# First attention: the band's mask of even heads is added by VectorE while it takes the row maximum, that of odd heads by a TensorE product as before

## The chip, the cores and the metric

The kernel runs on one core of one Trainium2 chip. The metric is the device time of one execution in microseconds (us), from the runs that were timed; the median before the change is 1633.51 us. A profiled execution gives the spans and durations below. An engine is called by its name: TensorE (PE in the profile; PEld is its weight load), VectorE (DVE), ScalarE (ACT), GpSimd (POOL), SyncE (SP, which issues transfers).

## The reference, cut to what matters

One decoder layer for 16 batches of 256 tokens with 256 features: a banded self-attention, a second attention over 77 context rows and the 256 tokens, and a mixture of eight experts of which two are used per token, each followed by a layer normalisation of the sum with its input. The change lies in the first attention. It has 16 heads of 16 features:

```
qkv = (x @ Wqkv).reshape(b, n, 3, H, HD)          # b 16, n 256, H 16, HD 16
attn = jnp.einsum('bhqd,bhkd->bhqk', q, k) * SCALE
mask = band_mask(n, W)                            # |i - j| <= 8
attn = jnp.where(mask[None, None], attn, jnp.float32(-1000000000.0))
attn = jax.nn.softmax(attn, axis=-1)
out = jnp.einsum('bhqk,bhkd->bhqd', attn, v)
...
x = _layernorm(x + _L0_attn_ref(x, L0_attn_Wqkv, L0_attn_Wproj, L0_attn_bproj), axis=-1)
```

## The kernel before, in words

Four stages follow each other: the first attention, the second attention, the experts and a closing normalisation. The first attention lies between about 36 and 425 us of the span.

In it, each of the 16 batches goes through a software pipeline, and each engine runs its own program; semaphores tie them. For one batch the first attention does this. TensorE makes the q and k features (`own_features`, b = 0 and 1) and the values (`own_values`) into the PSUM bank `a`; ScalarE takes the high bf16 part of q and k (line 627, `own`) and VectorE the rest (line 750, `own_res`), and only then may TensorE write the bank again. GpSimd splits the rest into two more bf16 planes (lines 902 and 903), and SyncE moves the planes to the rows of `qs` and `ks`.

A head is then worked twice. First come scores with queries on the partitions, for the row maximum alone: `maximum` of TensorE writes 128 x 272 numbers into one of two banks `sm` (even heads into bank 0, odd heads into bank 1). Of the 272 columns, 136 belong to each half of the tokens, since a block of 128 queries sees a window of 136 keys only. Three products do it: line 430 multiplies the identity with the mask table (0 in the band, -1e30 outside) and opens the accumulation, and the two products of line 433 add the scores. VectorE's `maximum` (line 757) reduces the 272 columns to the two negated maxima of each partition, in one instruction. TensorE may write head n only when VectorE has read head n - 2. When all 16 heads of a batch are reduced, GpSimd splits the maxima into three bf16 planes (from line 923), TensorE transposes them (line 484), ScalarE copies them (line 651) and SyncE puts them as three more rows into `qs`, against three rows of ones in `ks`. The second product (`scores`, lines 447 and 450) is transposed, has the maximum subtracted by these rows, and goes through ScalarE's exponential (line 644).

The order of the work is written out by hand. In a turn of the loop, TensorE runs the eight pairs of `scores` of batch s and puts the heads of `maximum` of batch s + 1 between them, all 16 by the fifth pair; also the features and values of later batches, and, from batch s - 1, the projection (line 494), the transpose of the normalised rows (line 506) and the projections q, k and v of the second attention. The features b = 1 (behind the second pair) wait for VectorE's line 750 of b = 0. VectorE has a list `due`: a piece with number m comes behind the first m heads of `maximum`. So the sum of line 792 and its statistics come behind heads 0 and 1, the `own_res` of b = 0 behind head 3, that of b = 1 behind head 5, the steps of `refine` (lines 815 to 825) between heads 5 and 7, `low_x` (line 830, which TensorE's q projection waits for) behind head 12, and the rest behind head 15.

The heads are told below by their number: head 2 is the third of the batch.

Of the kernel before, what the change touches and what calls it, by code (L numbers as in the profile page):

```python
# [7 lines left out]
B, N, C, H, D = 16, 256, 256, 16, 16  # L8
NCTX = 77
BAND = 8  # L10
P = 128
TT = N // P
KT = C // P
WIN = P + BAND
W0 = [0, N - WIN]
NK = N + NCTX
# [23 lines left out]
ROWS = 6 * D  # L40
# [9 lines left out]
IDENT, UPPER, MASK, EXPERT, LEVEL, LOWER, TILE, REGION, TOKEN, NOWHERE, NCONST = [sum(SIZES[:i]) for i in range(11)]  # L50
# [41 lines left out]
def alone(eng):  # L92

    eng.nop(nofuse=True)  # L94
# [54 lines left out]
def first_attention(nc, hbm, kept):  # L149
# [4 lines left out]
    ALU, ACT, AX = mybir.AluOpType, mybir.ActivationFunctionType, mybir.AxisListType  # L154
    ctx = ExitStack()
    with ctx:
        def sb(name, shape, dt=fp32):
            return ctx.enter_context(nc.sbuf_tensor("b_" + name, shape, dt))

        def sem(name):  # L160
            return ctx.enter_context(nc.semaphore("b_" + name))

        def bank(name):
            return ctx.enter_context(nc.psum_tensor("b_" + name, [P, 512], fp32))

        qs, ks, va, resid = (kept[n] for n in ("qs", "ks", "va", "resid"))
        const, identb, maskb, eps = kept["const"], kept["identb"], kept["maskb"], kept["eps"]
# [16 lines left out]
        cres = sb("cres", [P, KT * NCTX])  # L184
        cplanes = sb("cplanes", [P, 2, 3, KT * NCTX], bf16)
        pm = sb("pm", [P, 2, HU, TT * WIN])
        nm = sb("nm", [P, 2, H, TT])
        nmr = sb("nmr", [P, 2, TT, H])
        nmp = sb("nmp", [P, 2, TT, 3, H], bf16)
# [19 lines left out]
        sm_bank = [bank(f"sm{i}") for i in range(2)]  # L209
# [14 lines left out]
        sm_filled, sm_drained = sem("sm_filled"), sem("sm_drained")  # L224
# [14 lines left out]
        def batch(s):  # L239
            return Step(s, s % 2, s // 2, s, s)  # L240
# [132 lines left out]
        def _(pe):  # L373
# [49 lines left out]
            def maximum(st, n):  # L423

                if n % (H // HALVES) == 0:
                    pe.wait_ge(qk_loaded[st.par][n // (H // HALVES)], (st.half + 1) * 12 * 16)
                if st.since(1) or n >= 2:
                    pe.wait_ge(sm_drained, st.s * H + (n - 1))
                out = sm_bank[n % 2]
                nc.tensor.matmul(out[:, 0:TT * WIN], identb[:], maskb[:], start=True, stop=False,  # L430
                                 skip_group_check=True)
                for t in range(TT):
                    last = nc.tensor.matmul(  # L433
                        out[:, t * WIN:(t + 1) * WIN], qs[0:ROWS, st.par, n, t * P:(t + 1) * P],
                        ks[0:ROWS, st.par, n, W0[t]:W0[t] + WIN], start=False, stop=(t == TT - 1),
                        skip_group_check=True)
                last.then_inc(sm_filled, 1)

# [91 lines left out]
            for n in range(H):  # L530
                maximum(first, n)
            turn_maxima(first)

            def step(st):
# [3 lines left out]
                def more_maxima():  # L538
                    nonlocal n
                    if n < H and st.before(B - 1):  # L540
                        maximum(nxt, n)
                    n += 1
# [43 lines left out]
            last = batch(B - 1)  # L586
# [146 lines left out]
        def _(dve):  # L733
# [19 lines left out]
            def maximum(st, n):  # L753
                if n == 0 and st.since(2):
                    dve.wait_ge(nmp_ready, st.s - 1)
                dve.wait_ge(sm_filled, st.s * H + (n + 1))
                nc.vector.reduce_max(nm[:, st.par, n], sm_bank[n % 2][:, 0:TT * WIN].rearrange(  # L757
                    "p (t n) -> p t n", t=TT), AX.X, negate=True).then_inc(sm_drained, 1)

            def turn_out(st, g):  # L760
                dve.wait_ge(pv_filled, st.s * UNITS + (g + 1))
# [88 lines left out]
            for i in range(2 * TT):  # L850
                last = nc.vector.tensor_copy(kept["iota4"][:, i], const[:, EXPERT:EXPERT + NE])
# [3 lines left out]
            for n in range(H):  # L855
                maximum(batch(0), n)
# [22 lines left out]
            last = batch(B - 1)  # L879
# [9 lines left out]
        @block.gpsimd  # L889
        def _(pool):  # L890
            chain = Chain(pool, pool_seq)
            for at, value, done in ((ks[ROWS:ROWS + 3], 1.0, None), (va[:, :, :, C:], 1.0, None),
                                    (kept["onesb"][:], 1.0, None), (eps[:], EPS, None), (kept["count"][:], 0.0, ks_set)):
                chain.link(nc.gpsimd.memset(at, value))
            pool.nop(nofuse=True).then_inc(ks_set, 1)
# [69 lines left out]
def second_attention(nc, hbm, kept):  # L965
# [4 lines left out]
    ALU, ACT, AX = mybir.AluOpType, mybir.ActivationFunctionType, mybir.AxisListType  # L970
    x_out, wide, tiles, chunks, sms = hbm["x2"], TT * N, H * TT, TT + 1, 3
    ctx = ExitStack()
    with ctx:
        def sb(name, shape, dt=fp32):
            return ctx.enter_context(nc.sbuf_tensor("c_" + name, shape, dt))

        def sem(name):
            return ctx.enter_context(nc.semaphore("c_" + name))

        def bank(name):  # L980
            return ctx.enter_context(nc.psum_tensor("c_" + name, [P, 512], fp32))

        qs, ks, va = kept["qs"], kept["ks"], kept["va"]
# [3 lines left out]
        nm = sb("nm", [P, 2, H, TT])  # L987
# [17 lines left out]
        const, identb, maskb, eps = kept["const"], kept["identb"], kept["maskb"], kept["eps"]  # L1005
# [26 lines left out]
        sm_bank = [bank(f"sm{i}") for i in range(sms)]  # L1032
# [6 lines left out]
        sm_filled, sm_drained = sem("sm_filled"), sem("sm_drained")  # L1039
# [352 lines left out]
        def _(dve):  # L1392
            chain = Chain(dve, dve_seq)

            def maximum(st, n):
                if n == 0 and st.since(2):
                    dve.wait_ge(nmp_ready, st.s - 1)
                dve.wait_ge(sm_filled, st.s * tiles + (n + 1))
                nc.vector.reduce_max(nm[:, st.par, n // TT, n % TT:n % TT + 1], sm_bank[n % sms][:, 0:NK], AX.X,  # L1399
                                     negate=True).then_inc(sm_drained, 1)  # L1400

            def turn_out(st, g):
                dve.wait_ge(pv_filled, st.s * UNITS + (g + 1))
# [161 lines left out]
            for n in range(tiles):  # L1565
                maximum(first, n)
            for n in range(AHEAD):
                maximum(Step(1, 1, 0, 1, 1), n)
# [24 lines left out]
            last = Step(B - 1, 1, B // 2 - 1, B - 1, B - 1)  # L1593
# [448 lines left out]
def program(nc, hbm):  # L2042
# [12 lines left out]
    with ExitStack() as ctx:  # L2055
# [31 lines left out]
        for which, parts in (("1", HALVES), ("2", len(PARTS))):  # L2087
            kept["qk_loaded" + which] = [[ctx.enter_context(nc.semaphore(f"qk{which}_loaded{a}{b}"))
                                          for b in range(parts)] for a in range(2)]
        kept["rest_loaded2"] = [ctx.enter_context(nc.semaphore(f"rest2_loaded{a}")) for a in range(2)]  # L2090
        first_attention(nc, hbm, kept)
        second_attention(nc, hbm, kept)
        first.close()
# [83 lines left out]
```

## Time and profile before

| what | before |
|---|---|
| median of 3 runs | 1633.51 us (1627.91 to 1643.95) |
| the profiled execution's own time | 1635.12 us |
| its span | 1633.3 us |
| TensorE busy, share of the span | 1446.7 us, 89% |
| VectorE busy | 1087.6 us, 67% |
| ScalarE busy | 830.2 us, 51% |
| GpSimd busy | 930.7 us, 57% |
| mask products, line 430 | 256 in 16 batches |
| maxima, line 757 | 256, 107.5 us busy |

The busy time of an engine counts the time in which at least one of its instructions runs. Matmuls are pipelined: one that is shown with 0.28 us may start 0.12 us behind the one before it, so what a matmul costs the engine is the distance of starts and not its duration. The same holds to a smaller degree for VectorE, where an instruction is seen to start some 0.08 us before the one in front of it ends. In a timeline row, the bracket is the engine's idle time before the row and what ended it.

### The profile page before, as it was taken

What the parts mean: (1) busy time and instruction counts of PE and PEld (TensorE: products, weight loads), DVE (VectorE), ACT (ScalarE), POOL (GpSimd) and SP (SyncE); (2) the same over time, 40 slices, a digit from 0 to 9 for tenths busy, and PEclk for the clock granted to TensorE, in tenths of its full rate; (3) what the DMA queues carried; (4) which work ended last, traced back from release to release, by engine and by line L of the source; (5) the groups of instructions that cost most, each with busy time, mean ns of one, the idle gap of its engine ahead of it and who ended that gap; (6) DMA issues with size and microseconds to landing.
All of it is one profiled execution on the core that took longest, in us unless ns stands there. A gap on an engine that the chain in (4) does not pass through costs nothing. (4 is left out here: it accounts for less than half of the span.)

```text
span 1633.3 us, 40115 instructions
## 1 busy us (share of the span) xinstructions
PE 1446.7 (89%) x12956; PEld 1218.9 (75%) x12956; DVE 1087.6 (67%) x2511; ACT 830.2 (51%) x1599; POOL 930.7 (57%) x1170
## 2 busy tenths in 40 slices
PE   4699999999859899999894799999999999999990
PEld 3577777777625555555553799999999999999990
DVE  3476776666558788788884666766756756657654
ACT  2244444444416566566563555555555555555545
POOL 4234434444210323323334689899899899889980
PEclk9999999999969999899997799999999999999995
DMA  6255665655733554354433565675665765665645
GB/s 170 68 132 135 148 156 125 160 138 129 189 82 101 179 151 145 101 143 139 117 105 110 187 225 196 217 232 181 225 225 184 243 204 194 243 193 180 202 107 212
DMA packets 193577, 268.30 MB, mean 164 GB/s; under 512 B 36112, under 2 KB 164320, under 8 KB 178528
## 3 DMA queue, kind: packets, MB, share of 16 engines
q1 hardware_dynamic: 177360, 246.23, 48.7%
q0 software_dynamic: 14304, 18.75, 5.6%
q10 hardware_dynamic: 1840, 2.41, 0.6%
q8 instruction: 39, 0.64, 0.2%
q14 instruction: 34, 0.28, 0.1%
HBM read 188.70 MB, written 52.65 MB: 148 GB/s over the span
## 5 line engine op out<-in xcount | busy, mean ns | idle before, releaser
L1399 DVE TENSOR_REDUCE c_nm<-c_sm 128x1 f32<-128x333 f32 x512 | 236.1, 488 | 32.6 <-PE c_sm L1143 30.1
L1927 POOL TENSOR_TENSOR e_wd<-wd_raw,e_wd 128x512 fp32r<-128x512 f32 x156 | 241.9, 1550 | 12.7
L1872 DVE TENSOR_TENSOR e_h<-e_u,e_silu 128x512 f32<-128x512 f32 x156 | 106.2, 681 | 207.5 <-PE e_u L1782 207.4
L1852 DVE TENSOR_TENSOR gu_lo<-gu_raw,gu_hi 128x1024 fp32r<-128x1024 f32 x156 | 195.8, 1256 | 32.3 <-ACT gu_hi L1810 32.2
L1810 ACT CAST gu_hi<-gu_raw 128x1024 fp32r<-128x1024 f32 x156 | 163.5, 1049 | 79.5 <-PE e_u L1782 55.0
L1329 ACT ACTIVATE c_pm<-c_st 128x512 f32<-128x512 f32 x256 | 138.7, 594 | 103.1 <-PE c_st L1156 102.8
L1143 PE MATMUL c_sm<-ks,qs 96*128 96x333 bf16 x512 | 162.9, 330 | 28.5 <-DVE c_nm L1399 10.9
L1913 POOL DMA_INDIRECT scratch_sum<-e_y,e_home x78 | 157.0, 2012 | 41.2 <-issue 25.7
L1795 PE MATMUL e_y<-e_wd,e_h_hi 128*128 128x256 f32 x624 | 178.9, 287 | 0.2 <-POOL e_wd L1927 0.2
L1780 PE MATMUL e_g<-e_x_hi,gu_hi 128*128 128x256 f32 x624 | 175.1, 281 | 4.0 <-DVE e_h L1872 2.6
L1797 PE MATMUL e_y<-e_wd,e_h_lo 128*128 128x256 f32 x624 | 176.3, 283 | 0.0
L1796 PE MATMUL e_y<-e_wd,e_h_hi 128*128 128x256 f32 x624 | 175.6, 281 | 0.0
L1781 PE MATMUL e_g<-e_x_lo,gu_hi 128*128 128x256 f32 x624 | 174.8, 280 | 0.0
L1782 PE MATMUL e_g<-e_x_hi,gu_lo 128*128 128x256 f32 x624 | 174.7, 280 | 0.0
L1782 PE MATMUL e_u<-e_x_hi,gu_lo 128*128 128x256 f32 x624 | 174.7, 280 | 0.0
L1781 PE MATMUL e_u<-e_x_lo,gu_hi 128*128 128x256 f32 x624 | 174.6, 280 | 0.0
L1780 PE MATMUL e_u<-e_x_hi,gu_hi 128*128 128x256 f32 x624 | 174.6, 280 | 0.0
L757 DVE TENSOR_REDUCE b_nm<-b_sm 128x2 f32<-128x272 f32 x256 | 107.5, 433 | 73.5 <-PE b_sm L433 71.0
L1877 DVE TENSOR_TENSOR e_h_lo<-e_h,e_h_hi 128x512 fp32r<-128x512 f32 x156 | 151.8, 973 | 2.8 <-ACT e_h_hi L1833 2.8
L1143 PEld LDWEIGHTS c_sm<-ks,qs 96*128 96x128 bf16 x512 | 50.2, 101 | 106.2 <-DVE c_nm L1399 67.4
L1833 ACT CAST e_h_hi<-e_h 128x512 fp32r<-128x512 f32 x156 | 96.7, 620 | 64.4 <-DVE e_h L1872 64.4
L1926 POOL CAST e_wd<-wd_raw 128x512 fp32r<-128x512 f32 x156 | 125.7, 806 | 5.1 <-DMA wd_raw<-in_wd 4.9
(208 smaller groups left out, 4097.7 us busy)
## 6 DMA issues: line engine op xcount, KB each, us to landing
gu_raw<-in_wg SPq DMA_DIRECT2D x39, 1024.0 KB, 6.4
gu_raw<-in_wu SPq DMA_DIRECT2D x39, 1024.0 KB, 9.1
wd_raw<-in_wd SPq DMA_DIRECT2D x39, 1024.0 KB, 4.7
qs<-b_own SPq DMA_DIRECT2D x192, 64.0 KB, 2.4
ks<-b_own SPq DMA_DIRECT2D x192, 64.0 KB, 2.8
e_xs<-scratch_xs SPq DMA_DIRECT2D x39, 260.0 KB, 8.1
scratch_q<-b_planes SPq DMA_DIRECT2D x16, 384.0 KB, 2.9
scratch_k<-b_planes SPq DMA_DIRECT2D x16, 384.0 KB, 4.9
```

Of the source, the lines that this page charges most:

```text
L1143: last = nc.tensor.matmul(out[:, 0:NK], qs[0:ROWS, st.par, h, t * P:(t + 1) * P], ks[0:ROWS, st.par, h, 0:NK], start=True, stop=True)
L1399: nc.vector.reduce_max(nm[:, st.par, n // TT, n % TT:n % TT + 1], sm_bank[n % sms][:, 0:NK], AX.X, negate=True).then_inc(sm_drained, 1)
L1780: nc.tensor.matmul(out, hi, x_hi[:, k], start=(k == 0), stop=False)
L1781: nc.tensor.matmul(out, hi, x_lo[:, k], start=False, stop=False)
L1782: last = nc.tensor.matmul(out, lo, x_hi[:, k], start=False, stop=(k == KT - 1))
L1795: nc.tensor.matmul(out, hi, wd[:, st.par, m, 0], start=(m == 0), stop=False)
L1796: nc.tensor.matmul(out, hi, wd[:, st.par, m, 1], start=False, stop=False)
L1797: last = nc.tensor.matmul(out, lo, wd[:, st.par, m, 0], start=False, stop=(m == FM - 1))
L1810: nc.scalar.copy(gu_hi[:, :, :, cut], gu_raw[:, st.par, :, :, cut]).then_inc(gu_high, 1)
L1852: nc.vector.tensor_tensor(gu_lo[:, :, :, cut], gu_raw[:, st.par, :, :, cut], gu_hi[:, :, :, cut], ALU.subtract).then_inc(gu_split, 1)
L1913: pool.indirect_dma_start(out=hbm["sum"], out_offset=bass.IndirectOffsetOnAxis(ap=home[:, st.par, t:t + 1], axis=0), in_=y[:, st.par, t], ...
L1927: nc.gpsimd.tensor_tensor(wd[:, st.par, cut, 1], wd_raw[:, cut], wd[:, st.par, cut, 0], ALU.subtract).then_inc(wd_split, 1)
```

## The change

For even heads TensorE no longer multiplies the identity with the mask table: the two score products each open and close their own half of the bank. VectorE adds the fp32 mask table to each half of 136 columns and takes its maximum in the same instruction (`tensor_tensor_reduce`), with the sum written to a new SBUF tile `masked`. That is one such instruction for each half, and each has a second one behind it that writes its maximum out. The wait for the filled bank stands on an empty instruction in front (`alone`). Odd heads stay as they were. Since the new instruction gives the maximum and not its negative, the negation is dropped for odd heads and in the second attention too, and the three rows of `ks` hold -1 in place of 1.

```diff
@@ TensorE, maximum of the first attention
-                nc.tensor.matmul(out[:, 0:TT * WIN], identb[:], maskb[:], start=True, stop=False,
-                                 skip_group_check=True)
+                if n % 2:
+                    nc.tensor.matmul(out[:, 0:TT * WIN], identb[:], maskb[:], start=True, stop=False,
+                                     skip_group_check=True)
                 for t in range(TT):
                     last = nc.tensor.matmul(
                         out[:, t * WIN:(t + 1) * WIN], qs[0:ROWS, st.par, n, t * P:(t + 1) * P],
-                        ks[0:ROWS, st.par, n, W0[t]:W0[t] + WIN], start=False, stop=(t == TT - 1),
+                        ks[0:ROWS, st.par, n, W0[t]:W0[t] + WIN], start=(n % 2 == 0), stop=(n % 2 == 0 or t == TT - 1),
                         skip_group_check=True)
@@ VectorE, maximum of the first attention
-                nc.vector.reduce_max(nm[:, st.par, n], sm_bank[n % 2][:, 0:TT * WIN].rearrange(
-                    "p (t n) -> p t n", t=TT), AX.X, negate=True).then_inc(sm_drained, 1)
+                if n % 2:
+                    nc.vector.reduce_max(nm[:, st.par, n], sm_bank[1][:, 0:TT * WIN].rearrange(
+                        "p (t n) -> p t n", t=TT), AX.X).then_inc(sm_drained, 1)
+                else:
+                    alone(dve)
+                    for t in range(TT):
+                        last = nc.vector.tensor_tensor_reduce(
+                            masked[:, n // 2 % 2, t], sm_bank[0][:, t * WIN:(t + 1) * WIN],
+                            const[:, MASK + t * WIN:MASK + (t + 1) * WIN], 1.0, -3.0e38, ALU.add, ALU.max,
+                            nm[:, st.par, n, t:t + 1])
+                    last.then_inc(sm_drained, 1)
@@ GpSimd, the rows of ks
-            for at, value, done in ((ks[ROWS:ROWS + 3], 1.0, None), (va[:, :, :, C:], 1.0, None),
+            for at, value, done in ((ks[ROWS:ROWS + 3], -1.0, None), (va[:, :, :, C:], 1.0, None),
@@ VectorE, maximum of the second attention
-                nc.vector.reduce_max(nm[:, st.par, n // TT, n % TT:n % TT + 1], sm_bank[n % sms][:, 0:NK], AX.X,
-                                     negate=True).then_inc(sm_drained, 1)
+                nc.vector.reduce_max(nm[:, st.par, n // TT, n % TT:n % TT + 1], sm_bank[n % sms][:, 0:NK], AX.X).then_inc(sm_drained, 1)
```

VectorE's program in the middle of a loop turn, from behind line 750 of b = 1 to `low_x`, in the kernel before. `b_sm0` and `b_sm1` are the banks of even and odd heads.

```order
L815 TENSOR_TENSOR b_newton<-b_rstd 128x2 [waits b_rstd_ready]
L757 TENSOR_REDUCE b_nm<-b_sm0 128x2 [waits b_sm_filled]
L819 SCALAR_TENSOR_TENSOR b_newton<-b_mv,b_newton 128x2 [waits b_dve_seq]
L757 TENSOR_REDUCE b_nm<-b_sm1 128x2 [waits b_sm_filled]
L821 TENSOR_SCALAR b_newton<-b_newton 128x2 [waits b_dve_seq]
```

The same place with the change (its lines 827 to 833 are the 815 to 821 of before, and `ISA` is the name shown for the new instruction and for the one that writes its maximum):

```order
L827 TENSOR_TENSOR b_newton<-b_rstd 128x2 [waits b_rstd_ready]
L766 ISA b_masked,b_nm<-b_sm,consts 128x136 [waits b_sm_filled]
L766 ISA b_nm 128x1
L766 ISA b_masked,b_nm<-b_sm,consts 128x136
L766 ISA b_nm 128x1
L831 SCALAR_TENSOR_TENSOR b_newton<-b_mv,b_newton 128x2 [waits b_dve_seq]
L761 TENSOR_REDUCE b_nm<-b_sm 128x2 [waits b_sm_filled]
L833 TENSOR_SCALAR b_newton<-b_newton 128x2 [waits b_dve_seq]
```

Each even head has four instructions on VectorE where it had one; nothing else on VectorE is moved.

TensorE's program at the fifth pair, from the scores of head 8 on, in the kernel before:

```order
L447 MATMUL b_st<-maskb,identb 128x272 [waits b_st_drained]
L450 MATMUL b_st<-qs,ks 128x136 x2
L430 MATMUL b_sm<-maskb,identb 128x272 [waits b_sm_drained]
L433 MATMUL b_sm<-ks,qs 128x136 x2
L447 MATMUL b_st<-maskb,identb 128x272 [waits b_st_drained]
L450 MATMUL b_st<-qs,ks 128x136 x2
L430 MATMUL b_sm<-maskb,identb 128x272 [waits b_sm_drained]
L433 MATMUL b_sm<-ks,qs 128x136 x2
L506 MATMUL b_m<-consts,b_xn 128x128 [waits b_res_ready,b_xn_ready]
```

and with the change:

```order
L450 MATMUL b_st<-maskb,identb 128x272 [waits b_st_drained]
L453 MATMUL b_st<-qs,ks 128x136 x2
L436 MATMUL b_sm<-ks,qs 128x136 [waits b_sm_drained]
L436 MATMUL b_sm<-ks,qs 128x136
L450 MATMUL b_st<-maskb,identb 128x272 [waits b_st_drained]
L453 MATMUL b_st<-qs,ks 128x136 x2
L433 MATMUL b_sm<-maskb,identb 128x272 [waits b_sm_drained]
L436 MATMUL b_sm<-ks,qs 128x136 x2
L509 MATMUL b_m<-consts,b_xn 128x128 [waits b_res_ready,b_xn_ready]
```

The mask product of the even head is gone, the wait now stands on its first score product, and the order is the same.

## Rows read from the trace of the kernel before

**Rows 1.** Busy time by stretch: us (count) per engine, PE clock, DMA share, GB/s.
```profile
36.00:60.00 24.00, 14.26 (x86) 9.55 (x84) 10.52 (x22) 2.33 (x6) 2.13 (x5) 1.00 0.34 89
200.00:300.00 100.00, 93.17 (x977) 77.20 (x976) 68.35 (x182) 45.13 (x116) 42.03 (x66) 1.00 0.60 146
```
**Rows 2.** Groups on VectorE: count, busy us, mean ns, idle before.
```profile
L757 DVE TENSOR_REDUCE b_nm<-b_sm 128x2 f32<-128x272 f32 x256 | 107.5, 433 | 73.5 <-PE b_sm L433 71.0
...
L836 DVE TENSOR_TENSOR b_res<-b_m,b_planes 128x512 f32<-128x512 f32 x32 | 21.6, 674 | 19.3 <-ACT b_planes L668 13.5 <-ACT b_planes L664 5.8
L774 DVE TENSOR_TENSOR b_joined<-b_turned,b_rden 128x128 f32<-128x128 f32 x64 | 18.8, 294 | 1.7
...
L805 DVE BATCH_NORM_AGGREGATE b_mv<-b_stats 128x2 f32<-128x6 f32 x32 | 3.8, 160 | 0.2
...
L1484 DVE MATCH_VALUE_LOAD c_topi<-c_top,c_logit 128x8 f32 x32 | 2.5, 77 | 0.3
```
**Rows 3.** Waits of TensorE and its weight load, 60 to 420 us.
```profile
PE b_a L378 <- DVE b_own_res L750: 15.8, 14, 1.1
...
PEld b_a L378 <- DVE b_own_res L750: 18.4, 14, 1.3
...
PEld b_sm L430 <- DVE b_nm L757: 5.4, 23, 1.1
```
**Rows 4.** Timeline, heads 2 and 3 of one turn: start, us, engine, operation.
```profile
207.10 0.69 DVE L792 TENSOR_TENSOR b_total<-b_m,resid 128x512 f32<-128x512 f32 x1 [0.79 <-PE b_m L494]
...
208.41 0.28 PE L430 MATMUL b_sm<-maskb,identb 128*128 128x272 bf16 x1
...
208.49 0.58 ACT L627 CAST b_own<-b_a 128x512 bf16<-128x512 f32 x1 [3.57 <-PE b_a L378]
208.53 0.28 PE L433 MATMUL b_sm<-ks,qs 96*128 96x136 bf16 x2
...
208.85 0.44 DVE L757 TENSOR_REDUCE b_nm<-b_sm 128x2 f32<-128x272 f32 x1 [0.21 <-PE b_sm L433]
...
209.37 0.41 DVE L757 TENSOR_REDUCE b_nm<-b_sm 128x2 f32<-128x272 f32 x1
...
209.69 0.68 DVE L750 TENSOR_TENSOR b_own_res<-b_a,b_own 128x512 f32<-128x512 f32 x1
...
210.42 0.38 PE L378 MATMUL b_a<-gu_hi 128*128 128x256 f32 x1 [1.13 <-DVE b_own_res L750]
```
**Rows 5.** Timeline, heads 4 to 15 of the same turn.
```profile
212.64 0.92 DVE L757 TENSOR_REDUCE b_nm<-b_sm 128x2 f32<-128x272 f32 x2 [2.27 <-PE b_sm L433]
...
214.49 0.42 DVE L819 SCALAR_TENSOR_TENSOR b_newton<-b_mv,b_newton 128x2 f32<-128x2 f32 x1
...
214.98 1.16 POOL L903 TENSOR_TENSOR b_own<-b_own_res,b_own 128x512 bf16<-128x512 f32 x1
...
215.18 0.98 DVE L821 TENSOR_SCALAR b_newton<-b_newton 128x2 f32<-128x2 f32 x1
...
216.54 0.79 DVE L757 TENSOR_REDUCE b_nm<-b_sm 128x2 f32<-128x272 f32 x2
...
217.24 0.44 DVE L762 STREAM_TRANSPOSE b_turned<-b_pv 128x256 f32<-128x256 f32 x1
...
217.73 0.44 DVE L757 TENSOR_REDUCE b_nm<-b_sm 128x2 f32<-128x272 f32 x1
...
219.44 0.43 DVE L757 TENSOR_REDUCE b_nm<-b_sm 128x2 f32<-128x272 f32 x1
...
219.89 0.69 DVE L830 TENSOR_TENSOR b_xnT<-b_m,b_xnT 128x512 fp32r<-128x512 f32 x1
...
220.63 0.50 PE L378 MATMUL b_m<-b_xnT,gu_hi 128*128 128x256 f32 x2 [0.29 <-DVE b_xnT L830]
...
222.61 0.44 DVE L757 TENSOR_REDUCE b_nm<-b_sm 128x2 f32<-128x272 f32 x1 [1.34 <-PE b_sm L433]
```
**Rows 6.** Timeline of VectorE in the last turn with maxima.
```profile
413.71 0.16 DVE L821 TENSOR_SCALAR b_newton<-b_newton 128x2 f32<-128x2 f32 x1
```

More of the change, by code:

```diff
@@ L186, in first_attention @@
         pm = sb("pm", [P, 2, HU, TT * WIN])
+        masked = sb("masked", [P, 2, TT, WIN])
         nm = sb("nm", [P, 2, H, TT])
```

## The prediction

> **What bounds the kernel now.** I read three views, in this order. The busy time by stretch comes first: in the steady part of the first attention TensorE is busy 93 of 100 us and VectorE 68 [rows 1]. By this alone TensorE is the bound, and a product taken from it looks like a gain. But a busy TensorE is one that has a matmul in flight, so the second view is its waits: in the loop it waits 14 times, once a turn, for VectorE's `own_res`: 15.8 us, and 18.4 us on the weight load's side [rows 3], some 1.1 to 1.3 us a turn. The third view, the timeline of one turn, shows what VectorE does there.
>
> Head 2 is the first of the stretch: VectorE waits 0.21 us for its bank, starts at 208.85, and then heads 2 and 3, the statistics and line 750 stand end to end; ScalarE, whose copy line 750 also needs, was done at 209.07. Line 750 ends at 210.37 and TensorE goes on at 210.42 [rows 4]. So here VectorE sets the time and not TensorE. The second such stretch is longer. VectorE waits 2.27 us for head 4 at 212.64; from there to the end of line 830 at 220.58 its instructions stand nearly end to end, and TensorE, ahead by 0.29 us, starts the q projection at 220.63 [rows 5]. Of each turn about 1.5 us and 8 us go by VectorE's pace. Five even heads lie in them that nothing else covers, as shown now.
>
> **What an even head costs.** Removed from TensorE: one 272-column product, which holds the engine for the distance of two starts, 208.41 to 208.53, 0.12 us [rows 4]. Its bank is filled by that much earlier.
>
> Removed from VectorE: one reduction of 433 ns mean [rows 2], which holds the engine for about 0.36 us when others stand behind it (two in 0.79 us, the second of them 0.43 long [rows 5]).
>
> Added on VectorE: two instructions that add 136 columns of PSUM to 136 of SBUF, and two that write a maximum out. No row shows this instruction. The nearest for the first is the 128-column TENSOR_TENSOR, 294 ns [rows 2]; with 8 columns more at one per cycle (512 columns take 674 ns, so (674 - 294) / 384 = 1.0 ns a column) it is 0.30 us. For the second the nearest rows are the MATCH_VALUE_LOAD, 77 ns, and the small BATCH_NORM_AGGREGATE, 160 ns [rows 2]. I take 0.08, since it has nothing to read from a tile, and let it wait for the whole of the instruction in front, as it needs that one's last element: 2 x (0.30 + 0.08) = 0.76, less the 0.08 us by which the next instruction starts early, 0.68 us, against 0.36 now. The extra per even head, e, is 0.32; I take **0.30 us**. Low bound: the four overlap as well as others do and the writes are nearly free, 2 x 0.21 = 0.42, e = 0.06. High bound: writes of 0.16 us, 2 x 0.46 - 0.08 - 0.36, e = 0.48. The middle value is chosen because two dependent instructions are unlikely to overlap fully.
>
> Line 757 of before pays its fixed part once for 272 columns (0.43 us against 0.28 us at one column a cycle), the new form pays one for each half. The Trainium skill states this against the change: in "VectorE: DVE Perf Modes", section on the TRN2 errata, a vector instruction has a fixed latency per instruction and small tiles pay it each time; its formula (N + 151) / 0.96 gives 299 ns for 136 columns, and the trace agrees for 128 columns (291 against 294 [rows 2]). By that page's other formula, 58 + N cycles for operands in SBUF, each half would be 202 ns and e, the writes aside, about nothing, which is rival 1 below; the same row of 294 ns speaks against it.
>
> **Where it lands, turn by turn.** Take one turn, with e for each even head.
> - Head 0: the sum of line 792 comes behind it and waits 0.79 us for TensorE [rows 4]. Hidden. If that wait were gone, e.
> - Head 2: VectorE starts 0.12 earlier and is longer by e: line 750 and with it TensorE move by e - 0.12.
> - Head 4: the same, e - 0.12, since VectorE waits for its bank too.
> - Head 6: lines 819 and 821, small operations, take 0.42 and 0.98 us and end when GpSimd's lines 902 and 903 end (216.14 and 216.16 [rows 5]); in the last turn, with no such GpSimd work, line 821 takes 0.16 [rows 6]. They wait for GpSimd, so e of head 6 is taken from that wait, of which 0.8 us is there. The end of line 903 itself moves with head 4. Hidden. The Trainium skill bears this out ("SBUF — State Buffer", section on who interferes with whom: a tensor_scalar in a two-port mode is blocked for the whole of a GpSimd instruction, while an instruction with at most one SBUF input is not touched).
> - Heads 8, 10, 12: VectorE has no waits but small gaps, 0.13 us before head 10 (line 762 ends at 217.68, the next starts 0.08 before that at the soonest, it starts at 217.73) and 0.08 before line 830 [rows 5]. 3e - 0.21.
> - Head 14: behind it VectorE waits 1.34 us for head 15 [rows 5]. Hidden.
>
> Sum of a turn: 5e - 0.45 = **1.05 us** at e = 0.30. Of what TensorE saves (8 x 0.12 = 0.96 us a turn) all but 0.24 falls into its own waits. Thirteen turns are of this kind, 13.7 us. The first turn has no work of the batch before, the last one with maxima no `own_res`: 0.5 us each. Before the loop the 16 heads of batch 0 are done alone, VectorE busy 10.5 of 24 us [rows 1] and waiting for TensorE on every second head, so of 8e = 2.4 us half is taken. Together 16 us. The dropped negation and the -1 in `ks` cost nothing: same instructions, same shapes. The later stages are moved as a whole.
>
> Against the profiled execution, 1635.1 us, that makes 1651; the median of the runs shown is 1.6 us lower, so I say **1650 us**, slower by 1%. A change of under 1% (16 us) is what a measurement of this kernel can't tell well from none.
>
> **Rivals.**
> 1. *TensorE was the bound after all, and the new form is cheap: faster.* The place is lines 750 and 830. It decides when an even head holds VectorE no longer than now plus 0.09 us (5e under 0.45): then the saved products count, up to 15 x 0.96 = 14 us, 1620. For it: TensorE's 93% and a low bound of e at 0.06, which alone gives 13 x -0.15, -2 us. Against: two fixed parts instead of one, and the waits of rows 3. Chance 0.07.
> 2. *The new instruction runs at less than one column a cycle, or is held by GpSimd's reads.* Doubling only the column part adds 0.28 us a head: e = 0.58, a turn 2.45, 13 turns 32 us, with the rest 37: 1670. Against: line 836, also PSUM with SBUF, takes 674 ns for 512 columns beside GpSimd work [rows 2]. For: no row shows this operation. Chance 0.16.
> 3. *The extra is absorbed*: a stretch I take as VectorE's has another owner, for instance ScalarE's copy in front of line 830, and only heads 2 and 4 count: 13 x (2 x 0.30 - 0.24) = 5 us and 2 us outside, 1641. Chance 0.12.
>
> The forecast, VectorE's extra on the path in five heads, has 0.65, and its own range is 1637 to 1662 (e from 0.15 to 0.48). The range 1633 to 1670 leaves out most of rival 1 and the upper part of rival 2. Faster by over 1% needs all of rival 1: 0.05. Within 1%, 1617 to 1650: rival 3, the lower half of the forecast, the rest of rival 1: 0.47. Slower by over 1%: the upper half of the forecast and rival 2: 0.48.
>
> **What would show it.** Two halves and two writes of an even head add to 0.66 us or so against 0.36: this is e, read from the distance of starts. TensorE comes to its wait for line 750 0.12 us earlier and line 750 ends e - 0.12 later, so that wait grows by e a turn, from some 1.2 us to 1.5; a turn grows from head 2 of one to head 2 of the next by 1.05 us; lines 819 and 821 get shorter together by about e; the waits for head 15 and of line 792 shrink by e or stay. VectorE's busy share in 200 to 300 us rises to about 74%, while TensorE's falls below 93%. I am wrong if an even head is at 0.45 us or less, or if it is at 0.65 and the turn does not grow; or if the experts' stage changes its time, for which I see no reason.

## The result, and the profile after

The changed kernel takes 1642.09 us in the median of 20 runs (1634.75 to 1651.41) against 1633.91 us before (20 runs, 1625.27 to 1643.95). The ratio is 1.0053, 95% interval 1.0039 to 1.0068: slower by 0.5%, or 8 to 9 us. In a second series it was 1.0045 (1.0025 to 1.0064). A ratio is always to the kernel before in the same series of runs, and isn't quite the quotient of the two medians. The forecast was 1650 us in a range of 1633 to 1670. Its sign held; the change of time, 8.2 us by the medians, is half of the 16 us forecast, and most of it is not where the forecast put it.

First the busy times by stretch of the changed kernel; this row answers to the second of [rows 1].

```profile
200.00:300.00 100.00, 90.16 (x938) 73.25 (x938) 69.74 (x279) 44.60 (x115) 43.03 (x68) 1.00 0.61 144
```

TensorE is busy 3.0 us less of 100, VectorE only 1.4 us more: 69.7% where the forecast had 74%. The groups of instructions of VectorE (count, busy us, mean ns, idle before) say why; they answer to [rows 2]:

```profile
L766 DVE CUSTOM_DVE_ANT_0 b_masked<-b_sm,consts 128x136 f32<-128x136 f32 x256 | 65.4, 292 | 57.4 <-PE b_sm L436 55.6 <-issue 1.3
L761 DVE TENSOR_REDUCE b_nm<-b_sm 128x2 f32<-128x272 f32 x128 | 54.7, 427 | 18.3 <-PE b_sm L436 18.3
...
L766 DVE DVE_READ_ACCUMULATOR2_ANT b_nm<- 128x1 f32 x256 | 21.1, 83 | 0.0
```

The durations are those of the forecast (0.29 for 0.30 us, 0.083 for 0.08), but a duration is not the price. Here are heads 2 and 3 of one turn in the timeline (start, us, engine, operation, idle time before), which answer to [rows 4]:

```profile
210.49 0.28 PE L436 MATMUL b_sm<-ks,qs 96*128 96x136 bf16 x2
...
210.92 0.30 DVE L766 CUSTOM_DVE_ANT_0 b_masked<-b_sm,consts 128x136 f32<-128x136 f32 x1 [0.21 <-PE b_sm L436]
211.14 0.08 DVE L766 DVE_READ_ACCUMULATOR2_ANT b_nm<- 128x1 f32 x1
211.14 0.29 DVE L766 CUSTOM_DVE_ANT_0 b_masked<-b_sm,consts 128x136 f32<-128x136 f32 x1
211.36 0.08 DVE L766 DVE_READ_ACCUMULATOR2_ANT b_nm<- 128x1 f32 x1
211.36 0.24 DVE L817 BATCH_NORM_AGGREGATE b_mv<-b_stats 128x2 f32<-128x6 f32 x2
...
211.52 0.41 DVE L761 TENSOR_REDUCE b_nm<-b_sm 128x2 f32<-128x272 f32 x1
211.84 0.68 DVE L753 TENSOR_TENSOR b_own_res<-b_a,b_own 128x512 f32<-128x512 f32 x1
...
212.58 0.39 PE L379 MATMUL b_a<-gu_hi 128*128 128x256 f32 x1 [1.33 <-DVE b_own_res L753]
```

In the kernel before, the next instruction behind the reduction at 208.85 [rows 4] is this one:

```profile
209.21 0.24 DVE L805 BATCH_NORM_AGGREGATE b_mv<-b_stats 128x2 f32<-128x6 f32 x2
```

The second half starts 0.22 us behind the first, at the same moment as the first one's write. The write adds nothing to that distance, and the whole even head takes from 210.92 to 211.36, **0.44 us, against 0.36** (208.85 to the next start at 209.21, with the two statistics between head 2 and head 3): e is 0.08 us and not 0.30. The head also starts 0.43 us behind its score products, where it was 0.32 (208.53 to 208.85 [rows 4]). That delay of 0.11 us wasn't in the forecast, and it eats nearly all of the 0.12 us of the product that was saved. The forecast named "an even head is at 0.45 us or less" as a sign that it is wrong, and 0.44 us is that sign.

In the long stretch, which answers to [rows 5], the extra of head 6 does vanish as it was said to:

```profile
214.80 0.30 DVE L766 CUSTOM_DVE_ANT_0 b_masked<-b_sm,consts 128x136 f32<-128x136 f32 x1 [2.27 <-PE b_sm L436]
...
216.70 0.33 DVE L831 SCALAR_TENSOR_TENSOR b_newton<-b_mv,b_newton 128x2 f32<-128x2 f32 x1
...
222.01 0.69 DVE L842 TENSOR_TENSOR b_xnT<-b_m,b_xnT 128x512 fp32r<-128x512 f32 x1
```

The small operation behind head 6 is 0.33 us long where it was 0.42: it waits for GpSimd's end in both, and 0.09 us of that wait paid for head 6 (line 833, the 821 of before, is 0.97 us long where it was 0.98). From head 4 to `low_x` it is 7.21 us (214.80 to 222.01), against 7.25 before (212.64 to 219.89 [rows 5]). The wait of TensorE for `own_res`, 60 to 425 us, answers to the first of [rows 3]:

```profile
PE b_a L379 <- DVE b_own_res L753: 18.5, 14, 1.3
```

The wait grew by 2.7 us in 14 turns, 0.19 each: TensorE is there 0.12 us earlier, since the product in front is saved, and line 753 (the 750 of before) ends 0.08 + 0.11 - 0.12 = 0.07 us later.

**One turn in four pieces**, medians over the turns between starts on VectorE: from the sum (line 792) to `own_res` of b = 0 (A), to that of b = 1 (B), to `low_x` (C), to the next sum (D). The last column is the sum of the four medians; medians of whole turns lie within 0.03 us of it. The kernels e2 to e7 are the experiments below.

| us | A | B | C | D | turn |
|---|---|---|---|---|---|
| before | 2.65 | 3.79 | 6.34 | 12.52 | 25.30 |
| the change | 2.74 | 3.74 | 6.41 | 12.52 | 25.41 |
| e2, empty instruction alone | 2.72 | 3.80 | 6.35 | 12.51 | 25.38 |
| e3, TensorE's part alone | 2.53 | 3.68 | 6.35 | 12.54 | 25.10 |
| e4, VectorE's part alone | 2.85 | 3.86 | 6.48 | 12.53 | 25.72 |
| e5, no mask product at all | 2.53 | 3.56 | 6.34 | 12.42 | 24.85 |
| e7, heads 0, 6, 14 only | 2.66 | 3.79 | 6.34 | 12.53 | 25.32 |

A turn grows by 0.11 us, not by 1.05. Ahead of the loop, the 16 heads of batch 0 take 9.35 us on VectorE from the first start to the last end, against 9.14 before: 0.2 us more, where the forecast had 1.2. The second table sets stretches of the profiles beside the timed ratios. The stretch is from the first start of `low_x` to the last copy of the transposed maxima (line 651), some 13 turns; the drain is from there to the last copy of v (line 672).

| kernel | stretch, us | drain, us | ratio to before, 95% interval |
|---|---|---|---|
| before | 330.5 | 39.0 | |
| e10, before again | 330.9 | 39.6 | 1.0000 (0.9976 to 1.0023) |
| the change | 331.5 | 41.0 | 1.0053 (1.0039 to 1.0068) |
| e9, the change again | 331.2 | 39.8 | 1.0045 (1.0025 to 1.0064) |
| e1, sign alone | 330.4 | 39.0 | 1.0010 (0.9990 to 1.0031) |
| e2, empty instruction alone | 331.4 | 39.0 | 1.0125 (1.0089 to 1.0161) |
| e3, TensorE's part | 327.4 | 38.6 | 1.0006 (0.9982 to 1.0029) |
| e4, VectorE's part | 335.4 | 39.0 | 1.0047 (1.0021 to 1.0074) |
| e5, no mask product | 323.2 | 39.8 | 0.9980 (0.9960 to 1.0000) |
| e11, the same again | 323.2 | 41.5 | 0.9950 (0.9931 to 0.9969) |
| e6, all heads new | 352.0 | 39.5 | 1.0137 (1.0110 to 1.0165) |
| e7, heads 0, 6, 14 | 329.6 | 38.6 | 0.9994 (0.9974 to 1.0015) |
| e8, shifted code | 330.3 | 39.0 | 1.0011 (0.9990 to 1.0031) |
| e12, last three batches as before | 330.6 | 39.4 | 1.0009 (0.9992 to 1.0027) |

The stretch repeats within 0.6 us from profile to profile of one kernel (four of before or like it: 330.3 to 330.9), while whole runs of one kernel differ by 15 us. So the stretch settles what a few us of the total can't. The ratios come from four series (e1 to e4, e5 to e8, e9 to e11, e12), and the change itself was run in the first measurement and beside e10 and e11 only.

### The profile page after: what moved, and what is told of

Read it like the earlier page. It is cut to its first block and busy times, and to the rows that moved or that the text cites. A ratio compares the mean times of both kernels' runs of the same rounds, so it can differ in the third digit from the quotient of the medians.

```text
span 1639.7 us, 40365 instructions
## 1 busy us (share of the span) xinstructions
PE 1435.2 (88%) x12828; PEld 1203.9 (73%) x12828; DVE 1093.0 (67%) x2895; ACT 829.6 (51%) x1599; POOL 929.3 (57%) x1170
## 5 line engine op out<-in xcount | busy, mean ns | idle before, releaser
L1938 POOL TENSOR_TENSOR e_wd<-wd_raw,e_wd 128x512 fp32r<-128x512 f32 x156 | 241.8, 1550 | 12.7
L1791 PEld LDWEIGHTS e_g<-e_x_hi,gu_hi 128*128 128x128 f32 x624 | 118.8, 190 | 6.9 <-issue 4.2
```

What stands on the lines that cost most here:

```text
L1791: nc.tensor.matmul(out, hi, x_hi[:, k], start=(k == 0), stop=False)
L1938: nc.gpsimd.tensor_tensor(wd[:, st.par, cut, 1], wd_raw[:, cut], wd[:, st.par, cut, 0], ALU.subtract).then_inc(wd_split, 1)
```

## The experiments

Two theories stand in the expectations from e1 on. Theory V: VectorE's pace makes the loss, by the 0.08 us that an even head holds it longer and the 0.11 us by which a waiting head starts later. Theory K: TensorE does less, and its granted clock falls for it.

**e1, the sign.**

```diff
-            for at, value, done in ((ks[ROWS:ROWS + 3], 1.0, None), (va[:, :, :, C:], 1.0, None),
+            for at, value, done in ((ks[ROWS:ROWS + 3], -1.0, None), (va[:, :, :, C:], 1.0, None),
...
-                    "p (t n) -> p t n", t=TT), AX.X, negate=True).then_inc(sm_drained, 1)
+                    "p (t n) -> p t n", t=TT), AX.X).then_inc(sm_drained, 1)
```

(The second attention's reduction is changed in the same way.)

> The kernel before with the negation dropped alone: maxima of both attentions written without their sign, -1 in the three rows of ks. Same instructions and shapes. Both theories: no change, within 3 us of before. If a part of the change's 8 us came from the sign, it would be slower here by that part.

Measured: 1637.54 us, ratio 1.001 (interval 0.9990 to 1.0031), stretch 330.4 us, as before. The sign costs nothing that can be told from zero.

**e2, the empty instruction.**

```diff
+                if n % 2 == 0:
+                    alone(dve)
                 nc.vector.reduce_max(nm[:, st.par, n], sm_bank[n % 2][:, 0:TT * WIN].rearrange(
                     "p (t n) -> p t n", t=TT), AX.X, negate=True).then_inc(sm_drained, 1)
```

> The kernel before with the empty instruction that holds the wait put in front of VectorE's reduction of even heads, nothing else. Theory V (VectorE's pace: the new instructions hold it 0.08 us longer an even head, and the empty instruction makes a head that waits for TensorE start 0.11 us later): heads 2 and 4 start 0.11 us later after their last product (0.43 us in place of 0.32), a turn grows by 0.1 to 0.2 us, 1.5 to 3 us in all. Theory K (TensorE's granted clock falls at the begin and the end of the first attention because TensorE does less): no change, since TensorE's work is the same.

Measured: 1653.8 us, ratio 1.0125, far above both. In the first attention it does what theory V said, a little under its range of 0.1 to 0.2 us: a turn is 0.08 us longer, 0.07 of it in A. Its timeline at head 2:

```profile
211.15 0.28 PE L433 MATMUL b_sm<-ks,qs 96*128 96x136 bf16 x2
...
211.53 0.44 DVE L759 TENSOR_REDUCE b_nm<-b_sm 128x2 f32<-128x272 f32 x1 [0.27 <-PE b_sm L433]
```

From product to reduction 0.38 us in place of 0.32: the empty instruction costs 0.06, and the other 0.05 of the change's 0.43 belong to the new instruction itself (e4 has it too). Most of the loss lies in the second attention, from the first to the last copy of its maxima 379.1 us against 364.5, where nothing was edited. VectorE's waits of this kernel, 490 to 870 us, and its page's row of the instruction queue:

```profile
DVE c_nm L1401 <- issue: 14.5, 5, 3.7
```

```profile
q14 instruction: 55, 0.45, 0.1%
```

Before, the queue has 34 packets and VectorE no such wait. Four of the five waits are 3.4 to 3.7 us long (the fifth is 0.3), and nothing that the profile shows ends them. Packets of that queue stand in each of the four: 5 in 638 to 645 us, 4 each in 691 to 700, 744 to 753 and 797 to 806 us, and 18 in all between 640 and 850 us, where before has none. So VectorE stands still while its instructions are fetched, and e2 says something of the empty instruction only by its turn, and nothing by its time.

**e3, TensorE's part alone.** Even heads are reduced over the whole window, without the mask.

```diff
                 else:
-                    alone(dve)
-                    for t in range(TT):
-                        last = nc.vector.tensor_tensor_reduce(
...
-                    last.then_inc(sm_drained, 1)
+                    nc.vector.reduce_max(nm[:, st.par, n], sm_bank[0][:, 0:TT * WIN].rearrange(
+                        "p (t n) -> p t n", t=TT), AX.X).then_inc(sm_drained, 1)
```

> TensorE's part alone: the mask product of even heads is left out and VectorE reduces them with the plain instruction, without the mask, which changes only what is subtracted before the exponential. Theory V: heads 2 and 4 are filled 0.12 us earlier and VectorE is not longer, a turn is 0.1 to 0.25 us shorter, 1.5 to 3.5 us faster in all. Theory K: the clock is granted at half at the begin and the end of the first attention as with the change, and the kernel is slower than before by 3 to 7 us.

Measured: stretch 327.4 us, 3.1 us shorter, a turn 0.20 shorter in A and B alone: heads 2 and 4, filled earlier by one product each. That is inside theory V's range. The time is not lower, though (1638.08 us, ratio 1.0006, interval 0.9982 to 1.0029): that is 4 us above what the stretch saves. The interval reaches from 3 us less to 5 us more; it just leaves out the stretch's 3.1 us and leaves in the lower half of theory K's 3 to 7. K's claim on the start was wrong: half clock from 30 to 57 us stands in e4's trace and from 35 to 58 us in e10's too, where TensorE does all its products. The first profile of before has no record of the clock ahead of 58 us, so the 1.00 of its row for 36 to 60 us [rows 1] is no reading. And at the end of the first attention e3, whose TensorE has the products of the change, is granted the full clock (the row stands with e9).

**e4, VectorE's part alone.**

```diff
-                if n % 2:
-                    nc.tensor.matmul(out[:, 0:TT * WIN], identb[:], maskb[:], start=True, stop=False,
-                                     skip_group_check=True)
+                nc.tensor.matmul(out[:, 0:TT * WIN], identb[:], maskb[:], start=True, stop=False,
+                                 skip_group_check=True)
```

> VectorE's part alone: TensorE keeps the mask product of every head (the mask is added twice in even heads), VectorE has the new instructions. Theory V: head 2 is later by 0.08 + 0.11 us and head 4 by some 0.1, a turn grows by 0.2 to 0.35 us, 3 to 5 us in all, and more than with the change. Theory K: TensorE's activity is as before, so the clock is too, and the kernel is closer to before than the change is: at most 3 us slower.

Measured: 1642.54 us, ratio 1.0047, stretch 335.4 us, 4.9 us longer, and a turn 0.42 longer: 0.20 in A, 0.07 in B, 0.14 in C. That is theory V's direction, above its range of 0.2 to 0.35 us a turn. The two parts don't quite add: -0.20 and +0.42 make +0.22 a turn, the change has +0.11, and the difference lies mostly in C (0.15 in the two together, 0.07 with the change). Nor does the whole time follow the stretch: e4 loses as much as the change (1.0047 and 1.0053), with a stretch that is 3.9 us longer.

**e5, no mask product for any head**, and plain reductions.

```diff
-                nc.tensor.matmul(out[:, 0:TT * WIN], identb[:], maskb[:], start=True, stop=False,
-                                 skip_group_check=True)
```

> TensorE's part for all heads: no mask product before any maximum, the plain reduction on VectorE for all. The maximum is then one over the whole window, which leaves the softmax as it is. Theory V: e3 took 3.1 us off the stretch from the first line 830 to the last copy of line 651 (330.5 to 327.4 us), half the products and only those of heads that waited; twice the products, 5 to 7 us off that stretch, and the kernel 3 to 8 us faster than before. Rival (the stretch is VectorE's, TensorE's savings fall into waits): no more than e3, 327 us, and the time within 3 us of before.

Measured: 1629.03 us against 1632.75, ratio 0.998 (interval 0.9960 to 1.0000), stretch 323.2 us, 7.3 shorter. Twice the products gave a little over twice e3's gain, so the first attention isn't VectorE's everywhere: 16 products of 0.12 us are 1.9 us a turn, and 0.45 of them come through, 0.23 in B, 0.12 in A, 0.10 in D. This version is faster than both kernels, which e11 confirms. It leaves the mask to the second product, where it is needed; the maximum of the whole window is an upper bound of the band's, and subtracting it changes the softmax only if everything in a band falls too far under it, which depends on the inputs.

**e6, the change for all heads** (the new instructions for odd heads too, on bank 1, no mask product before any maximum).

```diff
-                if n % 2:
-                    nc.tensor.matmul(out[:, 0:TT * WIN], identb[:], maskb[:], start=True, stop=False,
-                                     skip_group_check=True)
...
-                            masked[:, n // 2 % 2, t], sm_bank[0][:, t * WIN:(t + 1) * WIN],
+                            masked[:, n % 2, t], sm_bank[n % 2][:, t * WIN:(t + 1) * WIN],
```

> The change for all 16 heads: no mask product before any maximum, the new instructions with their empty instruction on VectorE for all heads. Theory V: the stretch is 330.5 before, minus 5 to 7 for TensorE's part (as e5 is to show), plus 2 x 4.9 for VectorE's part (e4: 335.4), so 333 to 336 us, and the kernel 8 to 14 us slower than before. Rival, that the first attention is not where the 8 us of the change come from: stretch within 2 us of 331 and about the same time as the change, 1642.

Measured: 1653.7 us, ratio 1.0137, stretch 352.0 us. The rival is out: the first attention alone grew by 21.5 us. But the size is beyond theory V as well, and VectorE's waits in this kernel tell why:

```profile
DVE b_masked L763 <- issue: 9.6, 4, 3.2
DVE b_nm L763 <- issue: 4.4, 3, 1.8
```

Again there are 54 packets on the queue of instructions in place of 34, this time with the stalls in the first attention: 14.0 us. Without them the stretch would be 338 us; theory V had 333 to 336.

**e7, heads 0, 6 and 14 alone.**

```diff
+HID = (0, 6, 14)
...
-                if n % 2:
+                if n not in HID:
                     nc.tensor.matmul(out[:, 0:TT * WIN], identb[:], maskb[:], start=True, stop=False,
```

(The same condition stands in VectorE's `maximum` and in the flags of the score products.)

> The change for heads 0, 6 and 14 alone, those whose extra on VectorE was said to be hidden. Theory V: no loss and next to no gain: stretch 329.5 to 331 us, the kernel within 3 us of before. If an even head's price falls everywhere, the loss is 3/8 of that of e4's VectorE part less TensorE's saving, +1 us.

Measured: 1632.41 us, ratio 0.9994, a turn of 25.32 us against 25.30. These three heads together are covered, as the prediction said; they weren't tried one by one.

**e8, shifted code.**

```diff
         def _(dve):
+            for _ in range(80):
+                alone(dve)
```

> The kernel before with 80 empty instructions on VectorE at the start of the second attention, none in a turn of a loop. e2 lost 14.6 us in the second attention, whose code it doesn't touch, in waits on VectorE at every second turn, with 55 packets of instructions on one queue in place of 34. Theory: its 80 or so more instructions in the first attention moved the later code to where the loop's instructions are fetched anew. Then this kernel shows the same: the second attention (first to last copy of the maxima) grows from 364 to 375 us or more and the time is 10 to 18 us above before. Rival (e2's loss is an effect of the empty instructions where they stand): no change beyond 8 us, and 34 packets.

Measured: 1633.91 us, ratio 1.0011, 34 packets and no stall. The theory of e2 fell: 80 empty instructions ahead of the second attention don't do it. What makes VectorE fetch instructions in the turns of e2 and e6 stays open; it happened with two of the kernels that have more instructions in the turns of the first attention, and not with the change (37 packets).

**e9, e10 and e11: the change, before, and e5 again**, without an edit.

> The changed kernel again, for a second profile and more times beside before. Of its 8 us, 1.0 us lie in the steady stretch of the first attention (331.5 against 330.5 us); the rest is not placed. Theory S (the remainder is in the kernel): the stretch is 331 to 332 us again, the time 1.004 to 1.007 of before, and the half clock at 450 us, which made the drain of the last batch 2 us longer, comes again. Theory R (the remainder is scatter of the granted clock from run to run, and before's first profile was a lucky one): the stretch is the same, the half clock at 450 us doesn't come again, and the ratio is nearer 1.001 to 1.003.

> The kernel before again. Stretch 330 to 331 us in both theories, and the ratio to the other runs of before within 0.2% of 1. Its profile shows where e9's differs: theory S has the two apart by 6 us or more at the last instruction, with at least 2 of them by 470 us; theory R has them apart by 1 to 3 us.

> The kernel of e5 again, without any mask product before the maxima and with plain reductions. Stretch 323 us again and the time 0.997 to 0.999 of before; if its gain of 3.7 us was scatter, the ratio is at 1.0 or above.

Measured: e9 1640.4 us, ratio 1.0045; e10 1634.1 us, ratio 1.0; e11 1627.99 us, ratio 0.995. So the change's loss is real (theory S on the time: 1.0045 is in its 1.004 to 1.007), and e5's gain is too. The stretches came again, 331.2, 330.9 and 323.2 us. By the last instruction the profiles of e9 and e10 are only 1.9 us apart, which is theory R's number; but e9's profiled run took 1636.3 us, the third lowest of its kernel's twelve and 4 us under their median, so a single profile can't place the rest. What did come again is the half clock in the drain. Busy times of 437 to 450 us (us (count) of TensorE, its loads, VectorE, ScalarE, GpSimd; then the granted clock), of before (e10's row has 1.00 too), of the change, of e9 and of e3:

```profile
437.00:450.00 13.00, 10.38 (x111) 8.34 (x110) 6.24 (x15) 4.23 (x10) 3.64 (x4) 1.00 0.86 203
```

```profile
437.00:450.00 13.00, 11.87 (x120) 9.40 (x120) 6.09 (x17) 6.62 (x17) 3.64 (x4) 0.87 1.08 222
```

```profile
437.00:450.00 13.00, 11.21 (x110) 9.03 (x111) 5.54 (x14) 4.85 (x13) 3.64 (x4) 0.87 0.80 176
```

```profile
437.00:450.00 13.00, 10.26 (x110) 8.21 (x106) 6.29 (x16) 4.13 (x10) 3.64 (x4) 1.00 0.86 181
```

The clock is granted in full throughout in both profiles of before, and at half, 1.2 in place of 2.4 GHz, for 3.4 us in both of the change (0.87 in the mean of this window): from 439.3 us in the first, from 437.4 us in e9, 12.6 and 12.7 us behind the last copy of line 651. (The 448 to 450 us of e12's expectation and the 450 of e9's count from some 10 us ahead of the profile's zero.) A later half clock, which starts between 452 and 457 us, is in all of these profiles.

Fewer products alone don't bring the early one. e3 has TensorE's products of the change and not the half clock. e5 and e11 are one kernel; e5 is granted the full clock until 444.7 us, and in e11 the clock falls at 430.5 us, again 12.6 us behind that copy:

```profile
425.00:437.00 12.00, 9.78 (x82) 7.33 (x81) 4.89 (x16) 5.67 (x16) 0.00 (x0) 0.73 1.07 219
```

Of the six profiles of kernels that leave out eight or more mask products a batch to the end, four have it (both of the change, e6, e11) and two not (e3, e5); none of the eight others has it.

**e12, the change with batches 13 to 15 in the old form.**

```diff
-                if n % 2:
+                old = n % 2 == 1 or not st.before(13)
+                if old:
                     nc.tensor.matmul(out[:, 0:TT * WIN], identb[:], maskb[:], start=True, stop=False,
...
-                if n % 2:
+                if n % 2 or not st.before(13):
```

> The change, but with the form of before (mask product and plain reduction for all heads) for batches 13, 14 and 15, so that TensorE's work in the last turns is that of before. In both profiles of the change, and in none of before, TensorE's clock is granted at half for 3.4 us at 448 to 450 us, in the drain of the last batch. Theory A (it comes from the lower activity of the turns just ahead): no half clock before 460 us, the way from the last copy of line 651 to the last one of v is 39.0 us as before (41.0 and 39.8 with the change), three turns give 0.1 us back each, and the time is 1 to 3 us less than the change's. Rival B (it comes from the first attention as a whole, or is scatter): half clock at 445 to 455 us again, 40 to 41 us on that way, and the time of the change, 1.0045 to 1.0053 of before.

Measured: 1636.0 us (12 runs) against 1636.63, ratio 1.0009, interval 0.9992 to 1.0027; stretch 330.6 us, drain 39.4 us. Its turns ahead of batch 13 are the change's (25.39 us), its drain lies within those of before (39.0 and 39.6; e9 has 39.8), and the early half clock is gone:

```profile
437.00:450.00 13.00, 9.96 (x94) 7.95 (x94) 6.42 (x16) 3.52 (x9) 3.63 (x4) 1.00 0.93 198
```

Theory A on the place, but by more than it said: it had 1 to 3 us, and the ratio falls from 1.0045 and 1.0053 to 1.0009, 6 to 7 us, with an uncertainty of about 4. The change wasn't run beside e12, so this sets ratios of different series side by side, and the intervals of e12 and e9 overlap slightly. Thirteen of sixteen batches keep the change, and most of its loss is gone. Theory A's cause is not shown by this: see 6 below.

## Why the prediction was right, and where not

1. *Reading the bound.* Right. A TensorE that is busy 93 of 100 us is not the bound in A and B; e3 and e5 show how little of its savings come through: 0.20 of 0.96 us, 0.45 of 1.92 us a turn. The forecast had 0.24 for the first.
2. *What an even head costs.* This is the step that failed: "e is 0.32; I take 0.30 us", measured 0.08. The durations were right, the sum of them was wrong: the write adds nothing, and the second half starts 0.22 us behind a first half that is 0.30 long; "two dependent instructions are unlikely to overlap fully" is what the timeline refutes. The low bound, 2 x 0.21 with writes that are nearly free, was nearly the case (2 x 0.22). Of the two formulas of the Trainium skill ("VectorE: DVE Perf Modes", section on the TRN2 errata), (N + 151) / 0.96 gives 299 ns and the trace agrees with it for the duration (292); 58 + N cycles gives 202 ns and is near the distance of starts (0.22 us), which is what counts in a stretch that VectorE fills. But that table has 58 + N for operands in SBUF; for PSUM, where one operand of this instruction lies, it has 120 + N, 267 ns, which the trace agrees with neither as a duration nor as a distance. The forecast dismissed the 202 ns by a row of durations.
3. *What wasn't in the sum.* A head that waits for TensorE starts 0.11 us later behind its products: 0.06 for the empty instruction (e2), 0.05 for the new one. With e at 0.08 the forecast's 5e - 0.45 would be -0.05 us a turn; with this delay in head 2 it is +0.06 (head 4's is covered, see 4), measured +0.11.
4. *Heads 0, 6 and 14 hidden.* Right: e7, and the shorter line 819. *Heads 8, 10, 12.* C grew by 0.07, where 3e - 0.21 gives 0.03. *Head 4.* A part of the extra is hidden here too, which was missed: before, VectorE could start head 5 at 213.00 and starts it at 213.12, when its bank is filled. This wait covers 0.12 of the 0.08 + 0.11 us; 0.07 is left, the saved product gives 0.12, and B became 0.05 shorter.
5. *Sum.* 13.7 us were said for thirteen turns; 13 x 0.11 is 1.4, and the stretches say 0.3 to 1.2. The 1.2 us ahead of the loop were 0.2. Rival 1 had the right size of e (its point of decision was 0.09), but TensorE was still not the bound, so no 14 us came. Rival 3 had 1641 us, near the measured time, but with e at 0.30: that is its number and not its mechanism.
6. *"Or if the experts' stage changes its time ... The later stages are moved as a whole."* The loss of 7 to 9 us is mostly not in the turns at all, and the forecast put the rest at nothing. By e12 most of it goes with the form of the last three batches. How it comes about stays open. The drain behind them is longer by 0.2 to 2.0 us (39.8 and 41.0 against 39.0 and 39.6). From its end to the last instruction the change takes 1172.0 and 1169.9 us in its two profiles, and four profiles of before or like it 1166.6 to 1175.3, so the other 4 us or more aren't seen there. Nor can the granted clock carry them: over the twelve runs of e9 it is 0.9512 in the mean, to 0.9523 of before in the same series, and 0.0011 of 1634 us is 1.8 us, an estimate of the most that this difference costs, where the ratio says 7.4. e12's clock is further below that of its before (0.9502 to 0.9518), and e12 loses next to nothing. And e12 took both TensorE's savings and VectorE's new instructions out of those batches, so the two are not separated; e3 and e4, which separate them, have them in all batches.

So the sign and the range held by luck in good part: the loss of 14 us that was forecast for the turns is about 1, and one of some 6 us that the sum didn't have stood in for it.

## What to carry to other kernels

Price an instruction in a full queue by the distance between starts in a row of equal ones, not by its duration; and where the first one waits for another engine, look at the time from that engine's work to its start, which an empty instruction in front lengthens. Before work is moved between engines, ask whether it is needed: the mask of the maximum wasn't (e5, e11: 0.998 and 0.995 of before), where the inputs allow the larger maximum, and dropping it beat both ways of adding it. When a change of half a per cent doesn't show in the steady turns, undo it for the last turns alone: here that took most of the loss away, and told where it hangs before anything told why.

## What the runs showed that I had not expected

- The write of an accumulated maximum adds nothing to VectorE's pace here: it starts with the next main instruction (both at 211.14 us).
- Two kernels with more instructions on VectorE lost 14 us to fetching them: 54 and 55 packets on one instruction queue in place of 34, waits of up to 3.7 us with such packets in them and nothing else that holds the engine, once in a stage that wasn't edited (e2) and once in the one that was (e6). The number of added instructions alone doesn't decide it (e8).
- Taking products from TensorE shortened the stretch by 3.1 us (e3) and 7.3 us (e5) and the whole kernel by nothing that shows (e3, 1.0006) and by 3 and 8 us (e5 and e11, one kernel, 0.9980 and 0.9950). The mean granted clock of the timed runs was lower in all three (0.950, 0.949 and 0.949, to 0.952 to 0.954 of before in the same series). By estimate the differences, 0.003 and 0.004 of some 1635 us, are worth at most 5 and 7 us in e3 and e5, enough for the missing part; in e11 the clock is lower too and no part is missing; it was not tested by itself.
